# First norms and weights of two stages made in the stage before, and the gate projection as a pair of 64-row tiles

## What was changed

The four layer-norm products of pair 0 (two for the mean, two for the variance), the square, the root and the taps move into sections 24 to 30 of the last attention pair; the scan stage's weights are made by VectorE in sections 17 to 25 of it. Only three memsets stay at the start of the scan stage. The norms of pairs 0 and 1 for the experts are done in scan units 28 and 30 and the unit behind each, like the norms between pairs; the small weights of the experts are made by GpSimd instead of VectorE. The gate weights are no longer padded with zeros to 128 rows: the first half of the tokens uses rows 0 to 63, the second half rows 64 to 127, which hold the taps one column later.

```diff
+LN_IN = {24: ("mean", 0), 25: ("mean", 1), 27: ("var", 0), 28: ("var", 1)}
+LN_SQUARE_IN, LN_RSTD_IN, LN_TAPS_IN = (25, 26), 29, 30
+SET_IN = (17, 18, 19, 20, 21, 22, 23, 24, 25)
 def projected_in(sec, prev, more):
...
+    if not more and sec in LN_IN:
+        return LN_IN[sec]
     return None
...
 # attention, SyncE
+                for img in range(2):
+                    sp.wait_ge(s_top, img + 1)
+                    sp.dma_start(k.taps[C:P, img, PAD + 1:PAD + 1 + N], k.taps[0:C, img, PAD:PAD + N]).then_inc(s_low_rows[img], 16)
...
 # attention, ScalarE
+                def ln_square(h):
+                    act.wait_ge(s_centred, h + 1)
+                    act.activation(ln_sq[:, half_cols(h)], ln_xc[:, half_cols(h)], ACT.Square).then_inc(s_lnsq, 1)
+                def ln_log(h, at):
+                    ps = full(act, PAIRS - 1, at, ("var", h))
+                    act.activation(ln_sq[:, half_cols(h)], ps[:, :], ACT.Ln, bias=k.eps[:, 0:1]).then_inc(s_lnlog, 1)
...
+                def ln_rstd():
+                    act.activation(ln_sq[:, :], ln_sq[:, :], ACT.Exp, scale=-0.5).then_inc(s_lnrstd, 1)
+                    act.activation(a_exp[:, :, :], k.weight("a_log").rearrange("p (d h) -> p d h", d=2), ACT.Exp).then_inc(s_aexp, 1)
...
 # attention, VectorE, in the last pair
+                        if not more and made is not None and made[0] == "mean":
+                            ln_centre(made[1], at, made)
+                        if not more and sec in SET_IN:
+                            set_up(SET_IN.index(sec))
+                        if not more and sec == LN_TAPS_IN:
+                            ln_taps()
...
+                    if part == 1:
+                        dve.memset(k.taps[:, :, :], 0.0).then_inc(s_set, 1)
+                        dve.wait_ge(s_fold, 1)
+                        dve.tensor_tensor(bias_rest[:, :, :], tok_bias[:, :, :], bias_hi[:, :, :], ALU.subtract).then_inc(s_fold, 1)
...
 # attention, TensorE
+                    elif use is not None and use[0] == "mean":
+                        pe.matmul(take(p, at, use)[:, :], k.const("ln_avg"), k.X[:, 0, half_cols(use[1])],
+                                  start=True, stop=True).then_inc(s_full, 1)
+                    elif use is not None and use[0] == "var":
+                        pe.wait_ge(s_lnsq, use[1] + 1)
+                        pe.matmul(take(p, at, use)[:, :], k.const("ln_avg"), ln_sq[:, half_cols(use[1])],
+                                  start=True, stop=True).then_inc(s_full, 1)
...
+def norm_in(w):
+    if w % UNITS_M == 1 and w // UNITS_M + 1 < PAIRS:
+        return w // UNITS_M + 1
+    return {ALL_UNITS - 4: PAIRS, ALL_UNITS - 2: PAIRS + 1}.get(w)
...
 # scans, TensorE
                     for h in range(2):
-                        pe.matmul(take(("z", v, h))[:, :], w_z[:, d, :], src(0, h * HALF, HALF),
+                        rows, start = slice(h * C, (h + 1) * C), PAD + h * (1 + HALF)
+                        pe.matmul(take(("z", v, h))[:, :], w_z[rows, d, :], taps[rows, img, start:start + HALF],
                                   start=True, stop=True).then_inc(s_full, 1)
...
-                ln_mean(0)
-                ln_var(0)
                 pe.wait_ge(s_set, N_SET)
                 project(0)
...
 # scans, VectorE
+                def expert_tokens(pair):
+                    dve.wait_ge(s_rstd, pair * 2)
+                    dve.tensor_tensor(k.tokens[:, pair - PAIRS, :], xc[:, :], ln_buf[:, :], ALU.mult).then_inc(s_etok, 1)
...
 # experts, TensorE
-                pe.wait_ge(s_centre, 1)
-                centred(0)
-                variance(0)
                 router(0)
-                centred(1)
-                variance(1)
+                pe.wait_ge(s_logits_in, 1)
                 router(1)
+                pe.wait_ge(s_set, N_E_SET)
                 transpose_gates(0)
...
 # experts, GpSimd
-                for p in range(2):
-                    normalise(p)
+                pool.memset(gate_parts[:, :, :], 0.0).then_inc(s_set, 1)
+                pool.tensor_copy(ident16[:, :], k.const("ident")).then_inc(s_set, 1)
...
+                pool.wait_ge(s_sel, 16)
+                pool.tensor_copy(selector[:, :], gate_sel[:, :]).then_inc(s_set, 1)
```

More of the change, by code:

```diff
@@ L186, in setup_phase @@
     k.gn_b = keep("gn_b", [P, PAIRS])
+    k.w_z = keep("w_z", [P, 2, D_INNER])
+    k.w_tok = keep("w_tok", [P, 2, 2, D_TOK])
+    k.w_out = keep("w_out", [P, 2, C])
+    k.bias_parts = keep("bias_parts", [P, 2, D_TOK], BF16)
+    k.a_neg = keep("a_neg", [P, 2, M_HEADS])
+    k.skip_diag = keep("skip_diag", [P, 2, M_HEADS, P])
+    k.strict = keep("strict", [P, 2, P], F32R)
+    k.eps = keep("eps", [P, 1])
+    k.taps = keep("taps", [P, 2, TAPS_W])
     k.w_attn = k.keep_weights(early, "attention_weights", ATTN_PACK)
@@ L198 @@
 RING = 8
+PAD = 3
+TAPS_W = PAD + N + 5
+EPS_LN = 1e-5
 PROJECT = (("k", 0), ("k", 1), ("q", 0), ("q", 1))
@@ L219, in projected_in @@
         return "fold", 1
-    if at < len(PROJECT):
-        return (PROJECT[at][0], group + 1, PROJECT[at][1]) if more or group + 1 < GROUPS else None
+    if at < len(PROJECT) and (more or group + 1 < GROUPS):
+        return PROJECT[at][0], group + 1, PROJECT[at][1]
     if group == 0:
@@ L292, in attention_phase @@
         c_out = sb("c_out", [P, 1])
+        ln_xc = sb("ln_xc", [P, N])
+        ln_sq = sb("ln_sq", [P, N])
+        bias_hi = sb("bias_hi", [P, 2, D_TOK], BF16)
+        bias_rest = sb("bias_rest", [P, 2, D_TOK])
+        bias_mid = sb("bias_mid", [P, 2, D_TOK], BF16)
+        bias_rest2 = sb("bias_rest2", [P, 2, D_TOK])
+        a_exp = sb("a_exp", [P, 2, M_HEADS])
         ones = sb("a_ones", [P, C])
@@ L356, in attention_phase @@
         s_olog = sem("s_olog")
+        s_set = sem("s_set")
+        s_fold = sem("s_fold")
+        s_aexp = sem("s_aexp")
+        s_centred = sem("s_centred")
+        s_lnsq = sem("s_lnsq")
+        s_lnlog = sem("s_lnlog")
+        s_lnrstd = sem("s_lnrstd")
+        s_top = sem("s_top")
+        s_low_rows = [sem(f"s_low_rows{img}") for img in range(2)]
         GN_FIRST, GN_REST = slice(0, 1), slice(1, PAIRS)
@@ L417, in _ @@
                 sp.wait_ge(s_next_w, 16)
+                for img in range(2):
+                    sp.wait_ge(s_top, img + 1)
+                    sp.dma_start(k.taps[C:P, img, PAD + 1:PAD + 1 + N], k.taps[0:C, img, PAD:PAD + N]).then_inc(s_low_rows[img], 16)
+                for img in range(2):
+                    sp.wait_ge(s_low_rows[img], 16)
             @block.gpsimd
@@ L492, in project @@
                 def project(p, at, use):
-                    if use is not None and use[0] != "fold":
+                    if use is not None and use[0] in ("v", "k", "q"):
                         (values if use[0] == "v" else high)(p, at, use)
+                    if use is not None and use[0] == "var":
+                        ln_log(use[1], at)
                 def leave(p, d):
@@ L519, in body @@
                             reciprocals(p, at, u - 1)
+                        if not more and sec in LN_SQUARE_IN:
+                            ln_square(LN_SQUARE_IN.index(sec))
+                        if not more and sec == LN_RSTD_IN:
+                            ln_rstd()
+                def ln_square(h):
[4 more added lines that the diff above has]
+                    act.activation(ln_sq[:, half_cols(h)], ps[:, :], ACT.Ln, bias=k.eps[:, 0:1]).then_inc(s_lnlog, 1)
+                    act.wait_ge(s_lnlog, h + 1)
+                    act.sem_inc(s_free, 1)
+                def ln_rstd():
+                    act.activation(ln_sq[:, :], ln_sq[:, :], ACT.Exp, scale=-0.5).then_inc(s_lnrstd, 1)
+                    act.activation(a_exp[:, :, :], k.weight("a_log").rearrange("p (d h) -> p d h", d=2), ACT.Exp).then_inc(s_aexp, 1)
                 act.dma_start(k.w_attn[:, :], dram["w_attn"]).then_inc(s_small, 16)
@@ L649, in body, with ln_centre, ln_taps @@
                             scale_and_shift(1, GN_REST)
+                def ln_centre(h, at, use):
+                    ps = full(dve, PAIRS - 1, at, use)
+                    dve.tensor_tensor(ln_xc[:, half_cols(h)], k.X[:, 0, half_cols(h)], ps[:, :], ALU.subtract).then_inc(s_centred, 1)
+                    dve.wait_ge(s_centred, h + 1)
+                    dve.sem_inc(s_free, 1)
+                def ln_taps():
+                    dve.wait_ge(s_lnrstd, 1)
+                    for img in range(2):
+                        rows = head_rows(img)
+                        dve.tensor_tensor(k.taps[0:C, img, PAD:PAD + N], ln_xc[rows, :], ln_sq[rows, :], ALU.mult).then_inc(s_top, 1)
+                    dve.wait_ge(s_aexp, 1)
+                    dve.tensor_scalar(k.a_neg[:, :, :], a_exp[:, :, :], -1.0, None, ALU.mult).then_inc(s_set, 1)
@@ new lines, in set_up @@
+                def set_up(part):
+                    in_proj = k.weight("in_proj").rearrange("p (d c) -> p d c", d=2)
```

(153 more changed lines are left out.)

20 lines of the change are left out of this document (removed).

## The computation

```python
x = attention(group_norm(x), conditions) + x          # 16 images, 64 channels, 32 x 32 = 1024 tokens
t = to_tokens(x)
t = t + mamba(layernorm(t), fwd) + flip(mamba(flip(layernorm(t)), bwd))
t = t + experts(layernorm(t))                         # 8 experts, the two best of the router's logits

def mamba(x, in_proj, conv_w, conv_b, A_log, dt_bias, D, norm_w, out_proj):
    z, xbc, dt = split(x @ in_proj, [128, 128 + 192])        # gate, x and B and C, step
    xbc = silu(causal_conv(xbc, conv_w, 4 taps) + conv_b)
    dt, A = softplus(dt + dt_bias), -exp(A_log)
    y = ssd(x, dt, A, B, C) + x * D                          # scan in chunks, 4 heads of 32, state 32
    yg = y * silu(z)
    return yg * rsqrt(mean(yg * yg) + eps) * norm_w @ out_proj

def experts(x):
    p, i = top_k(softmax(x @ router_w + router_b), 2)
    return sum over k of p_k / sum(p) * (x @ expert_w[i_k] + expert_b[i_k])
```

## Baseline

| | |
|---|---|
| median of 3 runs | 2518.32 us (2517.84 to 2521.8) |
| profiled execution | 2514.9 us, span of its profile 2512.9 us |
| busy share | TensorE 94%, GpSimd 70%, VectorE 65%, ScalarE 52% |
| attention, 0 to 1454 us | TensorE 1403.9 us busy, VectorE 932.7, GpSimd 1079.8 |
| 1454 to 1472 us | TensorE 7.0 us busy, VectorE 14.4, clock granted 0.59 |
| scans, 1472 to 2310 us | TensorE 794.9 us busy of 838, GpSimd 636.2, VectorE 549.7 |
| 2332 to 2368 us | TensorE 21.0 us busy, VectorE 8.6, clock granted 0.60 |
| experts, 2368 to 2513 us | TensorE 130.5 us busy of 145 |

### One profiled run, no edit

How to read it: one execution, slowest core, us unless ns; L and a number is a source line. 1 busy time by engine, 2 the same in 40 slices (tenths; PEclk the granted TensorE clock), 3 DMA queues, 4 the chain that set the end, 5 groups by cost and what they waited for, 6 DMA issues and landing times. The chain is left out here.

```text
span 2512.9 us, 50428 instructions
## 1 busy us (share of the span) xinstructions
PE 2373.8 (94%) x20744; PEld 1401.4 (56%) x20744; DVE 1625.3 (65%) x2114; ACT 1297.1 (52%) x2024; POOL 1769.0 (70%) x1095
## 2 busy tenths in 40 slices
PE   6989999999999999999999969999999999998698
PEld 3544545445444445454454447777777777777232
DVE  5776666666666766766666446766667666676477
ACT  3545555555555555455555536565665656654221
POOL 3767777777777777777777837777777777776132
PEclk9999999999999999999999979999999999999799
DMA  4000000000000000000000000000000000000021
GB/s 112 1 9 1 1 9 1 1 10 1 9 1 1 9 1 1 9 1 1 9 1 1 1 14 2 10 10 2 10 2 10 10 2 10 2 10 2 17 51 43
DMA packets 8788, 25.29 MB, mean 10 GB/s; under 512 B 1776, under 2 KB 1776, under 8 KB 8560
## 3 DMA queue, kind: packets, MB, share of 16 engines
q1 hardware_dynamic: 8272, 20.75, 3.4%
q10 hardware_dynamic: 288, 1.32, 0.2%
HBM read 11.57 MB, written 4.19 MB: 6 GB/s over the span
## 5 line engine op out<-in xcount | busy, mean ns | idle before, releaser
L436 POOL TENSOR_TENSOR sums<-sums,prob 128x1024 f32<-128x1024 f32 x384 | 921.2, 2399 | 259.7 <-ACT prob L467 228.9
L570 DVE TENSOR_REDUCE half_max<-rows 128x2 f32<-128x1024 f32 x508 | 621.9, 1224 | 360.4 <-PE rows L781 359.2
L467 ACT ACTIVATE prob<-scores 128x1024 f32<-128x1024 f32 x512 | 497.6, 1024 | 410.1 <-PE scores L805 403.0
L820 PE MATMUL o_acc<-prob,v_keys 128*64 128x512 f32 x2048 | 486.0, 595 | 0.0
L1667 POOL TENSOR_TENSOR da_mask<-consts,da_high 128x512 fp32r<-128x512 f32 x256 | 303.9, 1187 | 227.3 <-DVE da_low L1494 131.0
L1667 POOL TENSOR_TENSOR da_mask<-consts,da_low 128x512 fp32r<-128x512 f32 x256 | 294.7, 1151 | 0.0
L820 PEld LDWEIGHTS o_acc<-prob,v_keys 128*64 128x64 f32 x2048 | 142.1, 137 | 254.5 <-issue 227.9
L781 PE MATMUL rows<-k_hi,q_hi 64*128 64x512 f32 x1016 | 232.5, 454 | 21.1 <-DVE half_max L570 20.8
L781 PEld LDWEIGHTS rows<-k_hi,q_hi 64*128 64x128 f32 x1016 | 95.6, 184 | 211.9 <-issue 149.2
L436 POOL TENSOR_TENSOR sums<-prob 128x1024 f32<-128x1024 f32 x64 | 151.6, 2369 | 84.6 <-ACT prob L467 84.6
L1532 DVE TENSOR_TENSOR weights<-bank,g 128x512 f32<-128x512 f32 x256 | 159.3, 684 | 72.2 <-ACT bank L1406 69.5
(11 more groups left out here) (238 smaller groups left out, 3696.1 us busy)
## 6 DMA issues: line engine op xcount, KB each, us to landing
taps<-taps SPq DMA_DIRECT2D x16, 256.0 KB, 2.9
X<-in_x_dram SPq DMA_DIRECT2D x6, 512.0 KB, 11.5
h_cond<-in_L_conv_q_cond_dram SPq DMA_DIRECT2D x16, 128.0 KB, 2.7
x_swap<-X SPq DMA_DIRECT2D x16, 128.0 KB, 2.4
out_dram<-X SPq DMA_DIRECT2D x16, 128.0 KB, 2.4
out_dram<-y_swap SPq DMA_DIRECT2D x16, 128.0 KB, 2.4
X<-in_x_dram SPq DMA_DIRECT2D x4, 256.0 KB, 4.4
h_cond<-in_L_conv_k_a_cond_dram SPq DMA_DIRECT2D x8, 128.0 KB, 2.7
```

What stands on the lines that cost most here:

```text
L436: pool.tensor_tensor(sums[:, u % 2, :, :], so_far, prob[:, t % RING, :, :], ALU.add).then_inc(s_sum, 1)
L467: act.activation(prob[:, t % RING, :, :], scores[t % 2][:, :, :], ACT.Exp, scale=float(C) ** -0.5).then_inc(s_exp, 1)
L570: dve.tensor_reduce(half_max[:, u % 2, :, i // 2, i % 2], rows_at(p, r)[:, :, :], AX_X, ALU.max).then_inc(s_rows_free, 1)
L820: mm = pe.matmul(o_acc[head_rows(x), :], v_keys[:, 1 - m, b, h * C:(h + 1) * C], prob[:, t % RING, x, :], start=(b == 0), stop=(b == STEPS ...
```

## Timing with the edit

Change in run time: -0.96%.

The kernel takes 2494.97 us (median of 4 runs, 2494.79 to 2495.06) against 2518.29 us before (2517.84 to 2521.8): 23.3 us less, a ratio of 0.9904 with a 95% interval of 0.9887 to 0.9921. The forecast was 2479 us, range 2467 to 2493. The profiled execution after has a span of 2493.2 us, 19.7 us under the 2512.9 us of the profile before; that profile was of an execution of 2514.9 us, faster than any of the timed ones, so the pair of traces shows less than the times do.

What follows compares the result with a forecast made beforehand. TensorE was taken to bound the kernel inside the scans and only wait at the two stage borders; 10.5 + 14 + 15 = 39.5 us off 2518.3 gave 2479 us, range 2467 to 2493.

Steps and rivals of the forecast that it cites:

- gate projection: In each of 31 scan units, side-by-side 64-row matmuls save 0.45 us after a bank wait, 14 us in all.
- scans' start: Border between attention and scans: 16 us go, the attention stage pays 3.8 us, partly hidden, and 3 us; net 10.5 us less.
- The experts' start: Border between scans and experts: 22.5 us less to the first gated tokens, two norms cost twice 3.8 us; net 15 less.
- VectorE work: In the attention stage, some 14 us of VectorE work in its gaps, charged with 3 us.
- The norm's products: In the attention stage, eight fp32 passes cost 3.8 us, partly hidden because the last sums on GpSimd end that stage.
- The bank wait: In a scan unit, the second gate half waits for VectorE's first weights product, leaving 0.45 of 0.9 us gain.
- The rival named in the forecast: Queues delayed some 1 us a section or unit eat the borders' 38 us, ending near 2524 us; slower: chance 0.02.

## Review

### Why the prediction missed its range

The main cause of the 23.3 us is the start of the experts' stage. With that part alone undone the kernel took 2510.43 us, 15.5 us more than the kernel after. The gate projection gives another 4.6 us (2499.57 us with 128-row products again) and the scans' start 2.8 (2497.75 us with it undone); 15.5 + 4.6 + 2.8 = 22.9 us. The forecast for the three was 15, 14 and 10.5 us, so it missed by 9.4 us at the gate projection and by 7.7 at the scans' start.

- **The experts' start: right.** The forecast was 22.5 us less from the stage's start to the first gated tokens and 7.6 us more in the scans, 15 us net. The runs show 24.4 and 9.0, and 15.5 us net by the medians. Both sides were read from the right rows: the second norm and the second router had stood in front of the first pair's gates, and the two norms were put into units where TensorE is busy nearly throughout.
- **The scans' start: a step that failed.** The forecast was 16 us off this border at a price of 3.8 us of products, partly hidden, and 3 us of VectorE work "in its gaps"; net 10.5. The 16 us did go, but the attention stage ended 15.6 us later, and undoing the part cost only 2.8 us. The term that was mis-sized is the VectorE work. Its idle time in that stage was not free time: each row maximum releases the bank that TensorE's next row product waits for, so whatever stands in VectorE's queue between two maxima holds TensorE. With the set-up moved behind the last maximum, the same operations on the same engine, the kernel took 2486.29 us, 8.7 us less than the kernel after, and TensorE's waits for the maxima fell from 6.3 to 1.3 us. In the traces the stretch from the row maximum in front of the set-up to the stage's last one is 8.6 us longer with the set-up in it (72.98 against 64.38), so the set-up cost some 9 us and not 3. Some 1.6 us of this is a lower clock that not every execution shows.
- **What else the attention stage paid.** The traces add up to the 15.6 us. The norm's products cost 4.2 us: 2.1 for the two of the mean, and 2.1 for the two of the variance (25.0 us against 22.9 from the last row maximum to the end of the last output product, with the set-up at either place). That is the forecast's 3.8, but none of it was hidden, and a net of 10.5 had counted some 2.5. The end of the stage was not reckoned at all: TensorE waits for GpSimd's last sums 1.9 us longer (5.41 against 3.52), and the product behind them takes 1.97 instead of 1.08 us, at a granted clock of 0.50 instead of 1.00. So 8.6 + 4.2 + 1.9 + 0.9 = 15.6 us.
- **The gate projection: the step that failed most.** The forecast was that a pair of 64-row products halves 1.88 us, that a wait for a PSUM bank takes half of this back, and that 0.45 us a unit, 14 us in all, is left. In about two scan units of three 0.2 us is left, and 4.6 us in all. The price that was missing is the change of shape: segment products, gate projection and token products had all been 128 rows high, and the gate projection alone now is not. With both halves in rows 0 to 63, one after the other, a unit needs 0.39 us more than with 128-row products; side by side it needs 0.62 us less than that. So 0.23 us is left. The bank wait is there too, at 0.25 us where some 0.45 was reckoned: in these units the second half starts 0.25 us behind the first, 0.05 us behind the end of VectorE's first weights product. In the first two units, where no weights product is in the way, the halves start within 0.01 us of each other.
- **One unit in four gains nothing from the pair.** In the units with a norm between pairs, ScalarE is later with the segment exponentials, and the second half of the pair waits longer for its bank. Seven such waits stand in the kernel after between 1500 and 2230 us, 2.0 us in total, against 3.5 us before, and those units come out 0.2 us later. The first two units, at half the clock, gained most: against the kernel with 128-row products they save 0.6 and 1.6 us.
- **The rival named in the forecast came true in part.** It had the borders' gain eaten by in-order queues that are delayed in every section and unit. That is what happened in the attention stage, but not in the experts' part, so the time stayed well under the 2518 us of before.

### What to carry to other kernels

Idle time of an engine is only room for more work if nobody waits for the instruction behind it: move set-up work to where the engine's queue holds no releases, even if that is a few sections later (8.7 us here for the same instructions). A pair of half-height products among full-height ones is to be charged with the change of shape on both sides, 0.39 us here. Work at the start of a stage, where all engines wait for one chain, can be worth moving even into units where TensorE is busy nearly throughout: here it gave 24.4 us and cost 9.0.

### What the runs showed of the hardware

Beside the price of a change of shape, two things had not been expected. A copy of VectorE of 64 x 4 elements took 0.15 us at the start of the scan stage before, with GpSimd idle:

```profile
1461.60 0.15 DVE L1591 COPY w_tok<-mamba_weights 64x4 f32<-64x4 f32 x1
```

After, in the attention stage, the first of the two such copies took 0.15 us too, with GpSimd idle, and the second took 2.24. It ended at 1401.54, where GpSimd's sums ended as well (1396.29 + 5.22 = 1401.51):

```profile
1399.30 2.24 DVE L762 COPY w_tok<-mamba_weights 64x4 f32<-64x4 f32 x1
```

```profile
1396.29 5.22 POOL L474 TENSOR_TENSOR sums<-sums,prob 128x1024 f32<-128x1024 f32 x2 [1.53 <-ACT prob L505]
```

So part of the set-up's price between the maxima is time in which VectorE stood behind a GpSimd instruction. GpSimd took longer beside VectorE too: its last four sums of the attention stage took 11.41 us in the kernel after, where VectorE's two products for the taps ran at the same time (4.56 us), and 9.88 with the set-up moved behind the last maximum, where those products came behind the sums (2.47 us). The Trainium skill, on the page GPSIMD Engine Reference, section Key points, names a contention of GpSimd and VectorE for SBUF interfaces in VectorE's 2-port modes or with two SBUF inputs; the rows of these traces agree, with 2.1 us for one small copy. They do not show in which mode the copy, with its one SBUF input, ran.

The other is that TensorE's granted clock fell in the kernel after to 0.66 from 1410 to 1414 us, between its levels of 1.2 and 2.4 GHz over that stretch, just behind two stretches of 4 us in which it had been busy for 3.2 and 2.3 us, so that VectorE's delay was paid for a second time, with some 1.6 us. Such a gap did not always bring it. In the same trace TensorE was busy for 2.25 us from 1384 to 1388 and kept 1.00. Three more of the kernels tried have their set-up between the maxima: with the experts' start undone, and with 128-row gate products, the clock stayed at 1.00 there; with both halves in the same rows it fell to 0.61 at another place, from 1388 to 1392 us.
